# Writing out the engines' loops over the blocks in a gather, CIN and MLP kernel

## The chip, the cores and the metric

The kernel runs on one core of one Trainium2 chip. The metric is the device time of one execution in microseconds. The median of three runs before the change is 1300.88 us (1298.23 to 1301.72).

## What is computed

1024 samples have 39 categorical fields. Each field picks a row of 16 values from its own table, so that a sample becomes an array X0 of 39 x 16. Three layers of a compressed interaction network follow, then a small MLP:

```
e = stack([tbl_f[ids[:, f]] for f in range(39)], axis=1)    # B x 39 x 16
Xi = X0 = e
for W, b in layers:                                         # H = 128 outputs each
    Xi = einsum('hjk,bjd,bkd->bhd', W.reshape(H, 39, Fi), X0, Xi) + b
    res.append(Xi.sum(axis=2))
h = concat([concat(res), dense_ctx])                        # 384 + 16 features
y = relu(relu(h @ W_top1 + b_top1) @ W_top2 + b_top2) @ W_top3
```

## The kernel before, in words

The batch is cut into 8 blocks of 128 samples. A block has 128 x 16 = 2048 columns (sample, d), in 4 chunks of 512 columns or 16 tiles of 128. Every engine has its own program, and they meet only through semaphores. Each program is a hand-written order over 160 slots a block (16 tiles of 10 banks), in its function `block_of`. Work of later stages and of the next block is put between the slots at fixed numbers.

- SyncE (`chunk_inputs`, `shift`, lines 380 to 543) copies the block's rows into shifted and repeated forms and issues nearly all transfers.
- GpSimd (`block_of` from line 637, loop at L674) multiplies shifted by plain rows for layer 1 (L369), takes the low parts after ScalarE has made the high parts (L379), copies the cross rows of one unit by a transfer of its own (`cross_rows`), and gathers the table rows two blocks ahead, one indirect transfer a field (L572).
- TensorE (`block_of` from line 1112, loop at L1202) does for each slot three multiplications into one bank of PSUM (L1127, L1128, L1129: high by high, low by high, high by low parts), 512 columns each, and 384 in the last of a tile's ten banks. They make layer 2's products of the tile with four fields. Between them stand the units of layer 1 for the next chunk (L1042 to L1048), the sums over d for the third layer (L1070), and in slots 19 to 38 the 78 small multiplications of the third layer for the block before (L1078). Six banks go round in a ring: before it fills one, TensorE waits for its reader of six uses ago.
- ScalarE (`block_of` from line 746, loop at L823) reads five of each tile's ten banks, scaling each field's 128 columns by a per-row value (L761), and makes the high parts (L699).
- VectorE (`block_of` from line 899, loop at L997) reads the other banks with a running sum (L921, L919), and sums all terms of a tile up (L896). Its waits are set at lines 913 (its own last-but-one step), 915, and 917 (TensorE's bank). An operation that waits on two semaphores carries both, or one stands ahead of it as an instruction of its own.

Blocks are run in three ways. Block 0 and block 7 are always written out in the program, since their edges differ. The blocks between are the turns of a loop: blocks 1 to 6 on TensorE, VectorE and ScalarE (`Fori(1, BLOCKS - 1)`, six turns), blocks 1 to 5 on GpSimd and SyncE (`Fori(1, BLOCKS - 2)`, five turns), whose block 6 is written out as well. In a loop the number k of the block is in a register of the engine, and each semaphore value and address that depends on it is worked out by register instructions ahead of the operation:

```
with pe.Fori(1, BLOCKS - 1) as k:      # L1202
    block_of(k, False, True)
block_of(BLOCKS - 1, False, False)
```

`once(k)` is true where k is a plain number of Python and false for a register. It only chooses special cases of the first and the last block, and how an address is formed (lines 434 and 442). On SyncE, `next_ids`, `block_at` and the waits of `load_x0`, `load_x0_t` and `diagonal` take k as register or number.

Of the kernel before, what the change touches and what calls it, by code (L numbers as in the profile page):

```python
# [20 lines left out]
BLOCKS = B // BLOCK_ROWS  # L21
# [104 lines left out]
def cin_tower(nc, ids, dense_t, w0_fwd, w0_rev, w1, w2, b0, b1_rows, b2, ident, mask,  # L126
              w_top1, w_top1_dense, b_top1, w_top2, b_top2, w_top3, out, tables):
    with ExitStack() as ctx:
# [274 lines left out]
        def _(sp):  # L403
# [21 lines left out]
            def next_ids(k):  # L425

                if once(k) and k == 1:
                    for part in range(COPIES):
                        sp.wait_ge(emb_first_in[part], 16 * (PARTS[part + 1] - PARTS[part]))
                else:  # L430
                    sp.wait_ge(emb_in, 16 * F * (k - 1))
                src = ids[k] if once(k) else ids[bass.ds(k, 1)].rearrange("a p f -> (a p) f")
                sp.dma_start(ids_cur[:, :], src).then_inc(ids_in, 16)
# [65 lines left out]
            def chunk_inputs(k, c):  # L499

                chunk = CHUNKS * k + c
                last = once(k) and k == BLOCKS - 1
                sp.wait_ge(x0_in[c], x0_by(k, c))
                if not (once(chunk) and chunk < 2):
                    sp.nop(nofuse=True)
                    sp.wait_ge(z_set, UNITS * (chunk - 1))
                for g in range(COPIES):
                    sp.dma_start(x0_copies[F * g:F * (g + 1), c % 2, :],
                                 x0[0:F, CHUNK * c:CHUNK * (c + 1)]).then_inc(copies_in[c % 2], 16)
                sp.wait_ge(x0_twice_in[c], x0_by(k, c))  # L510
                sp.nop(nofuse=True)
                for t in range(UNITS):
                    shift(sp, k, c, t, range(COPIES))
                    if c == 0 and t in (1, 3, 5):
                        load_x0(k, 1 + t // 2)
                    if t == 1:
                        load_x0_t(k, c)
                    if t == 2:
                        diagonal(k if c > 0 else k - 1, (c - 1) % CHUNKS)
                    if once(chunk) and chunk == 1 and t in (3, 5):  # L520
                        load_x0(0, 2 + t // 4)
                    if c == CHUNKS - 1 and not last:
                        if t == 4:
                            store_rows(k + 1)
                        if t == 5:
                            store_by_d(k + 1)
                        if t == 6:
                            load_x0(k + 1, 0)
# [8 lines left out]
                chunk_inputs(0, c)  # L537
            next_ids(2)
            chunk_inputs(1, 0)
            with sp.Fori(1, BLOCKS - 2) as k:  # L540
                for c in range(1, CHUNKS):
                    chunk_inputs(k, c)
                next_ids(k + 2)
                chunk_inputs(k + 1, 0)
# [24 lines left out]
        def _(gp):  # L569
# [66 lines left out]
            def block_of(k, gathered, prepares, gathers):  # L636

                for p in range(SLOTS):
                    if prepares and p == (BY_D_AT if gathered == GATHERS_FIRST else BY_D_AT_0):
                        by_d(k + 1)  # L640
                    if once(k) and k == BLOCKS - 1 and p == TOP_HI_AT[0]:
                        clear_dense()
                    if once(k) and k == BLOCKS - 1 and p == TOP_LO_AT:
                        top_low()
                    for ahead, c, u in layer0_at(p):
                        if ahead == 0 or prepares:
                            pairs(gp, k + ahead, c, u)
                            cross_rows(k + ahead, c, u)
                    f, r = divmod(p - GATHER_FROM, GATHER_STEP)
                    if gathers and r == 0 and f >= 0:  # L650
                        if f == 0:
                            gp.wait_ge(rows_out, 16 * (k + 2))
                            gp.wait_ge(by_d_set, k + 2)
                            gp.wait_ge(ids_in, 16 * (k + 3))
                            gp.nop(nofuse=True)
                        gather(f)
                    f, r = divmod(p, GATHER_STEP)
                    if prepares and r == 0 and f + gathered < F:
                        if f == 0:
                            gp.nop(nofuse=True)  # L660
                        gather(f + gathered)
# [9 lines left out]
                if f == CROSS_FIRST:  # L671
                    cross_rows(0, 0, CROSS_AT)
            block_of(0, GATHERS_START, True, True)
            with gp.Fori(1, BLOCKS - 2) as k:  # L674
                block_of(k, GATHERS_FIRST, True, True)
            block_of(BLOCKS - 2, GATHERS_FIRST, True, False)
            block_of(BLOCKS - 1, 0, False, False)
# [9 lines left out]
        def _(act):  # L687
# [57 lines left out]
            def block_of(k, first, prepares):  # L745
                for p in range(SLOTS):
                    s, q = divmod(p, BANKS)
                    g = TILES * k + s
                    if once(k) and k == BLOCKS - 1 and p in TOP_HI_AT:
                        top_high(TOP_HI_AT.index(p))  # L750
                    if q in ACT_BANKS:

                        if q == ACT_BANKS[0] and s % TPC == 0:
                            act.wait_ge(x0_t_in[s // TPC % 2], x0_t_by(k, s // TPC))
                        n = ACT_BANKS.index(q)
                        if n == 0 and (s >= 2 or not first):
                            act.wait_ge(joined, JOINS * (g - 1))
                        act.wait_ge(bank_done, BANKS * g + q + 1)
                        for x in range(JB):
                            j = JB * q + x  # L760
                            ins = act.activation(terms[:, s % 2, :, JB * n + x],  # L761
                                                 ps_t[place_of("bank", p)][:, H * x:H * (x + 1)],
                                                 ACT.Copy, scale=x0_t[:, s, j:j + 1])
                        ins.then_inc(act_scaled, 1)
                    if p - 1 + SLOTS in Y_AT and not first:
                        store_y(k - 1, Y_AT.index(p - 1 + SLOTS))
                    if p == L2_FROM + L2_SLOTS and not first:
                        cin_features(k - 1)
                    if p - 1 in Y_AT:
                        if p - 1 == Y_AT[0] and not first:  # L770
                            act.wait_ge(l1_feat_set, k)
                        store_y(k, Y_AT.index(p - 1))
                    for ahead, c, u in layer0_at(p):
                        if ahead == 0 or prepares:
                            layer0(k + ahead, c, u)
# [44 lines left out]
            act.wait_ge(w1_split, W1_PIECES)  # L820
            act.wait_ge(w0_split, 2)
            block_of(0, True, True)
            with act.Fori(1, BLOCKS - 1) as k:  # L823
                block_of(k, False, True)
            block_of(BLOCKS - 1, False, False)

# [47 lines left out]
        def _(dve):  # L874
# [119 lines left out]
                if c == 1:  # L994
                    pairs(dve, 0, c, u)
            block_of(0, True, True)
            with dve.Fori(1, BLOCKS - 1) as k:  # L997
                block_of(k, False, True)
            layer0_bias(0)
            block_of(BLOCKS - 1, False, False)  # L1000
# [16 lines left out]
        def _(pe):  # L1017
# [181 lines left out]
            pe.wait_ge(w1_split, W1_PIECES)  # L1199
            block_of(0, True, True)  # L1200
            pe.wait_ge(w2_in, 16)
            with pe.Fori(1, BLOCKS - 1) as k:  # L1202
                block_of(k, False, True)
            block_of(BLOCKS - 1, False, False)

# [120 lines left out]
```

## Time and profile before

| what | value |
|---|---|
| median of three runs | 1300.88 us |
| profiled execution, its own time | 1302.08 us |
| span of the profiled execution | 1300.3 us |
| instructions in the span | 26523 |
| mean granted TensorE clock | 0.990 |
| TensorE busy (multiplications) | 1225.9 us, 94% |
| VectorE busy | 1121.9 us, 86% |
| ScalarE busy | 1032.3 us, 79% |
| GpSimd busy | 904.7 us, 70% |

The profile is one execution. PE is TensorE's multiplications, PEld its weight loads, DVE VectorE, ACT ScalarE, POOL GpSimd, SP SyncE. An engine's name with a q behind it is its sequencer, which reads register, branch and wait instructions; these are not counted as busy. The granted clock is TensorE's, as a share of full speed. A wait is put down to the last semaphore event that came before the instruction. "Issue" is idle time in which the engine waited for nothing that the profile shows. Multiplications overlap in the records, so the time from one start to the next is the better measure of their rate.

### The profile page before, as it was taken

What the parts mean: (1) busy time and instruction counts of PE and PEld (TensorE: products, weight loads), DVE (VectorE), ACT (ScalarE), POOL (GpSimd) and SP (SyncE); (2) the same over time, 40 slices, a digit from 0 to 9 for tenths busy, and PEclk for the clock granted to TensorE, in tenths of its full rate; (3) what the DMA queues carried; (4) which work ended last, traced back from release to release, by engine and by line L of the source; (5) the groups of instructions that cost most, each with busy time, mean ns of one, the idle gap of its engine ahead of it and who ended that gap; (6) DMA issues with size and microseconds to landing.
All of it is one profiled execution on the core that took longest, in us unless ns stands there. A gap on an engine that the chain in (4) does not pass through costs nothing. (4 is left out here: it accounts for less than half of the span.)

```text
span 1300.3 us, 26523 instructions
## 1 busy us (share of the span) xinstructions
PE 1225.9 (94%) x5812; PEld 980.2 (75%) x5812; DVE 1121.9 (86%) x2799; ACT 1032.3 (79%) x3023; POOL 904.7 (70%) x798
## 2 busy tenths in 40 slices
PE   0699999999999999999999998999999999999999
PEld 0367777878778877888778886888778788888676
DVE  0379999899988998899987999789988999989980
ACT  3168888799877888789887898789887999889872
POOL 7689778785887768786787769866787855535420
PEclk9989999999999999999999999999999999999999
DMA  7143342223322332223322333223422333211100
GB/s 241 31 90 83 79 83 66 56 75 80 79 62 51 78 81 65 63 55 91 77 64 47 84 80 67 66 53 81 82 65 48 78 78 84 61 50 44 38 17 1
DMA packets 161652, 90.17 MB, mean 69 GB/s; under 512 B 121594, under 2 KB 128334, under 8 KB 161233
## 3 DMA queue, kind: packets, MB, share of 16 engines
q1 hardware_dynamic: 149456, 83.25, 25.3%
q0 software_dynamic: 12032, 5.13, 3.1%
q8 instruction: 55, 0.90, 0.3%
q14 instruction: 109, 0.89, 0.2%
HBM read 21.20 MB, written 5.12 MB: 20 GB/s over the span
## 5 line engine op out<-in xcount | busy, mean ns | idle before, releaser
L761 ACT ACTIVATE terms<-ps_t,x_t 128x128 f32<-128x128 f32 x2560 | 849.6, 558 | 131.4 <-PE ps_t L1129 76.8
L921 DVE SCALAR_TENSOR_TENSOR dve_sum<-ps_t,x_t,dve_sum 128x128 f32<-128x128 f32 x1920 | 540.8, 343 | 59.5 <-PE ps_t L1129 54.0
L1127 PE MATMUL ps_t<-w_hi,x_hi 128*128 128x512 f32 (+1 forms) x1280 | 515.6, 403 | 19.0 <-issue 9.3
L1128 PE MATMUL ps_t<-w_lo,x_hi 128*128 128x512 f32 (+1 forms) x1280 | 502.4, 392 | 0.0
L1129 PE MATMUL ps_t<-w_hi,x_lo 128*128 128x512 f32 (+1 forms) x1280 | 501.7, 392 | 0.0
L379 POOL TENSOR_TENSOR z_lo<-z,z_hi 117x512 fp32r<-117x512 f32 (+1 forms) x216 | 280.7, 1300 | 247.9 <-ACT z_hi L699 246.1
L896 DVE TENSOR_REDUCE x<-terms 128x64 f32<-128x1408 f32 x256 | 411.8, 1609 | 0.0
L572 POOL DMA_INDIRECT emb<-in_tbl,ids_cur x273 | 266.9, 978 | 59.3 <-issue 44.5
L1127 PEld LDWEIGHTS ps_t<-w_hi,x_hi 128*128 128x128 f32 x1280 | 243.3, 190 | 78.8 <-issue 13.2
L1129 PEld LDWEIGHTS ps_t<-w_hi,x_lo 128*128 128x128 f32 x1280 | 243.2, 190 | 52.4
L1128 PEld LDWEIGHTS ps_t<-w_lo,x_hi 128*128 128x128 f32 x1280 | 244.1, 191 | 49.9
L369 POOL TENSOR_TENSOR z<-x_shifted,x_copies 117x512 f32<-117x512 f32 x215 | 280.0, 1302 | 1.2
L699 ACT ACTIVATE z_hi<-z 117x512 fp32r<-117x512 f32 x217 | 142.8, 658 | 47.7 <-POOL z L369 38.0
L921 DVE SCALAR_TENSOR_TENSOR terms<-ps_t,x_t,dve_sum 128x128 f32<-128x128 f32 x256 | 101.5, 501 | 0.0
L1078 PEld LDWEIGHTS ps_y<-y_sb,w_sb 128*128 128x128 f32 x624 | 91.0, 190 | 13.0 <-ACT y_sb L713 1.4
L1078 PE MATMUL ps_y<-y_sb,w_sb 128*128 128x128 f32 x624 | 92.3, 274 | 1.1 <-ACT y_sb L713 1.1
L1046 PE MATMUL ps_x<-z_hi,w_hi 117*128 117x512 f32 x186 | 78.9, 424 | 0.0
L1048 PE MATMUL ps_x<-z_lo,w_hi 117*128 117x512 f32 x186 | 73.2, 394 | 0.0
L1047 PE MATMUL ps_x<-z_hi,w_lo 117*128 117x512 f32 x186 | 73.2, 394 | 0.0
L921 DVE SCALAR_TENSOR_TENSOR dve_sum<-ps_t,x_t,b_sb 128x128 f32<-128x128 f32 x128 | 44.4, 347 | 30.5 <-PE ps_t L1129 30.3
L1070 PEld LDWEIGHTS ps_y<-x_diag,x 64*128 64x128 f32 x256 | 36.3, 186 | 24.3 <-issue 24.3
L1070 PE MATMUL ps_y<-x_diag,x 64*128 64x160 f32 x256 | 51.7, 322 | 0.7 <-DVE dve_sum L921 0.5
(147 smaller groups left out, 691.2 us busy)
## 6 DMA issues: line engine op xcount, KB each, us to landing
x_shifted<-x SPq DMA_DIRECT2D x651, 78.0 KB
x_copies<-x SPq DMA_DIRECT2D x93, 78.0 KB
emb<-in_tbl,ids_cur POOLq DMA_INDIRECT x273
x_diag<-rows_by_d SPq DMA_DIRECT2D x256, 9.8 KB
y_sb<-in_w SPq DMA_DIRECT2D x1, 2496.0 KB, 10.2
w_sb<-in_w SPq DMA_DIRECT2D x1, 2496.0 KB, 16.1
rows_by_d<-emb_by_d SPq DMA_DIRECT2D x8, 312.0 KB, 2.2
x_t<-rows_by_d SPq DMA_DIRECT2D x32, 78.0 KB, 2.2
```

Of the source, the lines that this page charges most:

```text
L369: eng.tensor_tensor(z[:, b, :], x0_shifted[:, place, :], x0_copies[:, c % 2, :], ALU.mult).then_inc(z_set, 1)
L379: eng.tensor_tensor(z_lo[rows, b, :], z[rows, b, :], z_hi[rows, b, :].bitcast(F32), ALU.subtract).then_inc(z_lo_set, 1)
L572: gp.indirect_dma_start(emb[:, D * f:D * f + D], None, tables[f], bass.IndirectOffsetOnAxis(ap=ids_cur[:, f:f + 1], axis=0)).then_inc(emb_ ...
L699: act.activation(z_hi[:, b, :], z[:, b, :], ACT.Copy).then_inc(z_hi_set, 1)
L761: ins = act.activation(terms[:, s % 2, :, JB * n + x], ps_t[place_of("bank", p)][:, H * x:H * (x + 1)], ACT.Copy, scale=x0_t[:, s, j:j + 1])
L896: dve.tensor_reduce(x2[:, s % 4, cols], terms[:, s % 2, cols, :], AX.X, ALU.add).then_inc(joined, 1)
L921: dve.scalar_tensor_tensor(to, t_j, x0_t[:, s, j:j + 1], b1_sb[:, :] if n == 0 else mine, ALU.mult, ALU.add).then_inc(dve_steps, 1)
L1070: ins = pe.matmul(to[:, Y_COLS * x:Y_COLS * (x + 1)], x2[rows, (s + x) % 4, :], x0_diag[rows, (s + x) % DIAG_RING, mine].rearrange("p b j ...
L1078: ins = pe.matmul(ps_y[:, 0:BLOCK_ROWS], w2_sb[:, j, :], y_sb[:, j, :], start=(j == 0), stop=(j == F - 1))
L1127: pe.matmul(ps, x1_hi[:, cols], w1_hi[:, js], start=True, stop=False)
L1128: pe.matmul(ps, x1_hi[:, cols], w1_lo[:, js], start=False, stop=False)
L1129: pe.matmul(ps, x1_lo[:, cols], w1_hi[:, js], start=False, stop=True).then_inc(bank_done, 1)
```

## The change

The loops of the five engines over the blocks become loops of Python, so that each block's instructions stand in the program one behind the other, with k as a plain number. Nothing else is changed: the order of the work on each engine, the buffers, the semaphores and their values are the same.

```diff
--- before.py
+++ after.py
@@ -537,7 +537,7 @@
                 chunk_inputs(0, c)
             next_ids(2)
             chunk_inputs(1, 0)
-            with sp.Fori(1, BLOCKS - 2) as k:
+            for k in range(1, BLOCKS - 2):
                 for c in range(1, CHUNKS):
                     chunk_inputs(k, c)
                 next_ids(k + 2)
@@ -671,7 +671,7 @@
                 if f == CROSS_FIRST:
                     cross_rows(0, 0, CROSS_AT)
             block_of(0, GATHERS_START, True, True)
-            with gp.Fori(1, BLOCKS - 2) as k:
+            for k in range(1, BLOCKS - 2):
                 block_of(k, GATHERS_FIRST, True, True)
             block_of(BLOCKS - 2, GATHERS_FIRST, True, False)
             block_of(BLOCKS - 1, 0, False, False)
@@ -820,7 +820,7 @@
             act.wait_ge(w1_split, W1_PIECES)
             act.wait_ge(w0_split, 2)
             block_of(0, True, True)
-            with act.Fori(1, BLOCKS - 1) as k:
+            for k in range(1, BLOCKS - 1):
                 block_of(k, False, True)
             block_of(BLOCKS - 1, False, False)
 
@@ -994,7 +994,7 @@
                 if c == 1:
                     pairs(dve, 0, c, u)
             block_of(0, True, True)
-            with dve.Fori(1, BLOCKS - 1) as k:
+            for k in range(1, BLOCKS - 1):
                 block_of(k, False, True)
             layer0_bias(0)
             block_of(BLOCKS - 1, False, False)
@@ -1199,7 +1199,7 @@
             pe.wait_ge(w1_split, W1_PIECES)
             block_of(0, True, True)
             pe.wait_ge(w2_in, 16)
-            with pe.Fori(1, BLOCKS - 1) as k:
+            for k in range(1, BLOCKS - 1):
                 block_of(k, False, True)
             block_of(BLOCKS - 1, False, False)
```

## Rows read from the trace of the kernel before

**Rows 1.** The page's busy table, whole span: engine, busy us (share) x instructions
```profile
PE 1225.9 (94%) x5812; PEld 980.2 (75%) x5812; DVE 1121.9 (86%) x2799; ACT 1032.3 (79%) x3023; POOL 904.7 (70%) x798
```
**Rows 2.** Table of waits: waiter <- waited for: us in total, times, longest
```profile
DVE dve_sum L921 <- PE ps_t L1129: 84.3, 110, 3.3
POOL z_lo L379 <- ACT z_hi L699: 246.1, 125, 10.1
...
PE ps_x L1044 <- DMA z_lo<-z_hi: 6.3, 9, 1.5
```
**Rows 3.** Timeline, PE, first L1127 of blocks 1 to 7: start, length [idle before]
```profile
215.84 0.39 PE L1127 MATMUL ps_t<-w_hi,x_hi 128*128 128x512 f32 x1
...
361.52 0.39 PE L1127 MATMUL ps_t<-w_hi,x_hi 128*128 128x512 f32 x1
...
513.40 0.49 PE L1127 MATMUL ps_t<-w_hi,x_hi 128*128 128x512 f32 x1 [2.42 <-issue]
...
663.11 0.49 PE L1127 MATMUL ps_t<-w_hi,x_hi 128*128 128x512 f32 x1 [2.25 <-issue]
...
812.99 0.49 PE L1127 MATMUL ps_t<-w_hi,x_hi 128*128 128x512 f32 x1 [2.25 <-issue]
...
962.89 0.49 PE L1127 MATMUL ps_t<-w_hi,x_hi 128*128 128x512 f32 x1 [2.35 <-issue]
...
1108.51 0.39 PE L1127 MATMUL ps_t<-w_hi,x_hi 128*128 128x512 f32 x1
```
**Rows 4.** Jump L1202, all, first, second: ns min/median/max, first and last start
```profile
L1202 PEldq COMPARE_BRANCH  x6: 76/4970/5110, 358.5 to 1105.7; - x6
...
L1202 PEldq COMPARE_BRANCH  x1: 244/244/244, 358.5 to 358.5; - x1
...
L1202 PEldq COMPARE_BRANCH  x1: 5110/5110/5110, 508.0 to 508.0; - x1
```
**Rows 5.** Timeline, PE, before and after the hole at the second jump
```profile
510.64 0.34 PE L1129 MATMUL ps_t<-w_hi,x_lo 128*128 128x384 f32 x1
...
514.53 0.63 PE L1127 MATMUL ps_t<-w_hi,x_hi 128*128 128x512 f32 x1
...
514.96 0.63 PE L1128 MATMUL ps_t<-w_lo,x_hi 128*128 128x512 f32 x1
```
**Rows 6.** Waits in 363.9 to 369.2 us, around the first jump
```profile
DVE dve_sum L921 <- PE ps_t L1129: 2.9, 1, 2.9
...
PE ps_t L1127 <- DVE dve_sum L921: 1.8, 1, 1.8
```
**Rows 7.** Low-clock stretches, first and fifth: us, busy per engine, PEclk, DMA
```profile
370.42:373.83 3.41, 3.41 (x11) 2.83 (x10) 3.41 (x10) 1.88 (x6) 3.08 (x4) 0.50 0.41 106
...
964.34:967.75 3.41, 3.41 (x9) 2.68 (x9) 0.57 (x3) 2.83 (x9) 2.18 (x3) 0.50 0.23 57
```
**Rows 8.** Timeline, PE, start of the third tile of blocks 1 and 7
```profile
233.42 0.40 PE L1048 MATMUL ps_x<-z_lo,w_hi 117*128 117x512 f32 x1
233.65 0.39 PE L1127 MATMUL ps_t<-w_hi,x_hi 128*128 128x512 f32 x1
...
1126.52 0.39 PE L1127 MATMUL ps_t<-w_hi,x_hi 128*128 128x512 f32 x1
```
**Rows 9.** VectorE's queue at L917, loop (520:655) and block 7 (1120:1230)
```profile
L917 DVEq ALU_OP  x59: 40/40/40, 522.0 to 654.5; - x59
...
L917 DVEq EVENT_SEMAPHORE  x59: 21/21/416, 1120.8 to 1229.2; - x59
```
**Rows 10.** Groups by line, PE: busy, mean ns, idle before and releasers
```profile
L1127 PE MATMUL ps_t<-w_hi,x_hi 128*128 128x512 f32 (+1 forms) x1280 | 515.6, 403 | 19.0 <-issue 9.3 <-ACT terms L761 6.2 <-DVE dve_sum L921 1.8
```
**Rows 11.** A wait of L917 and the operation behind it, block 7
```profile
L917 DVEq EVENT_SEMAPHORE  x1: 21/21/21, 1156.3 to 1156.3; - x1
...
1156.38 0.35 DVE L921 SCALAR_TENSOR_TENSOR dve_sum<-ps_t,x_t,dve_sum 128x128 f32<-128x128 f32 x1 [0.38 <-PE ps_t L1129]
```

## The prediction

> **What bounds the kernel now.** I read the page's busy table first. TensorE's multiplications cover 94% of the span and VectorE's work 86% [rows 1]. The table of waits says who is ahead of whom. VectorE waited 84.3 us in all for TensorE's bank products, and GpSimd 246.1 us for ScalarE [rows 2]. Those that supply TensorE and those that read its banks have time to spare, so the blocks' rate is TensorE's own, and only time in which TensorE stands or runs slowly can be won.
>
> So I looked for TensorE time that is not work, with the timeline at the first L1127 multiplication of each block [rows 3]. The differences of the starts are the block times: block 1 145.68 us (215.84 to 361.52), block 2 151.88, block 3 149.71, block 4 149.88, block 5 149.90, block 6 145.62. Blocks 1 to 6 are the six turns of one loop body on TensorE, with the same work in each, and yet block 1 is over 4 us shorter than its four followers. It is the only one whose head is not behind a backward jump. Block 6 also takes no gathers on GpSimd, so it isn't a plain comparison.
>
> The rows of the loop's own instructions (L1202) show the jump. Six COMPARE_BRANCH, of which the first took 244 ns, the second 5110 ns (the median of the six is 4970 ns), and the last, which falls through, 76 ns [rows 4]. The second was read at 508.0 us. The last multiplication already read started at 510.64 us, with 384 columns [rows 5]. Then TensorE stood for 2.42 us for "issue", which is nothing in the program, and went on at 513.40 [rows 3]. The four late jumps idle 2.42, 2.25, 2.25 and 2.35 us [rows 3]. At the first jump TensorE's own branch was short, but VectorE's loop has one too. VectorE stood 2.9 us there (the table names the bank product that came last, but that had long been done), and TensorE, with its banks unread, waited 1.8 us for it [rows 6].
>
> Each of the five holes drags a second cost behind it. A stretch of 3.41 us follows in which the granted clock is 0.50, the lower level of 1.2 GHz, while TensorE is busy all through it [rows 7]. In the second such stretch 512-column multiplications start 0.43 us apart (514.53, 514.96), and at the full clock 0.23 us apart (233.42, 233.65) [rows 5, 8].
>
> **The change part by part.**
>
> *TensorE's five backward jumps go.* The direct sum is by blocks. If blocks 2 to 5 run as block 1 does, they give back 6.20 + 4.03 + 4.20 + 4.22 = 18.65 us [rows 3]. The fifth slow stretch (the last line, [rows 7]) lies at the head of block 6 and costs 3.41 x (1 - 0.23/0.43) = 1.6 us more. Together 20.2 us. The same from below: idle 1.8 + 2.42 + 2.25 + 2.25 + 2.35 = 11.0 us [rows 3, 6], slow stretches 5 x 1.6 = 8.0, total 19.0. The missing 1.2 us is some 0.24 per hole: the record of the last multiplication reaches beyond the time when the next could have started (it lasts 0.34 us, [rows 5], and the full clock starts one of 512 columns every 0.23). I take the direct sum, 20.2, as it needs no model of the ends.
>
> *The other engines' jumps go.* VectorE stood 2.9 us at the first [rows 6]. From the second on TensorE's own hole and slow stretch cover that. With TensorE's hole alone gone it would surface as it did at the first jump, so it matters that both loops are written out. ScalarE's, GpSimd's and SyncE's jumps are covered by waits such as GpSimd's for ScalarE [rows 2], as block 2 shows: its one hole is the wait for VectorE. I cost them at nothing, and since they go too, no cover is needed.
>
> *The register arithmetic goes.* A stretch of the loop has 59 register additions at L917 at 40 ns, and a written-out stretch has none [rows 9]. They are read beside running VectorE work, and VectorE waits for TensorE anyway: nothing. If they were on the path, it would be a gain of 64 x 0.04 = 2.6 us a block, and block 7 would be that much shorter than block 1 in its shared part, which it isn't [rows 3, 8].
>
> *What comes in their place.* With constants the double wait of VectorE's first operation on a bank becomes an instruction of its own: 59 at L917 in 110 us of block 7 [rows 9], so 64 a block (four banks of each of sixteen tiles), at 21 ns. ScalarE and TensorE get some too. How much of it reaches TensorE is shown by block 7, which is already written out and whose first two tiles have the same work as block 1's. They take 18.01 us (1108.51 to 1126.52) against 17.81 (215.84 to 233.65) [rows 3, 8], so 0.20 more. Bounds: nothing, or 0.2 in each of blocks 2 to 6 and again in block 1, 1.2 us. I take 1.0, since block 7 is the nearest row to what the others become.
>
> *Fetching instructions.* Only longer straight code is added, and it is run once. The first turn of the loop and the written-out blocks 0 and 7 are run through for the first time as well, so their code too has to be brought while they run, and no "issue" wait of L1127 falls in them: all 9.3 us of it are the four jumps (2.42 + 2.25 + 2.25 + 2.35) [rows 3, 10]. Price by them: nothing. By the nearest row that shows a late fetch, the jump's, it would be 4.1 us for each that came late, which I keep as a rival.
>
> *Left as it is.* TensorE waited 6.3 us at nine places for GpSimd's copy of the cross rows [rows 2] and 6.2 us for ScalarE's reads of banks [rows 10], some 1.5 us a block together. They are what is late next. If straight GpSimd code, rid of its own register work, brought the copies in time, 0.7 us (6.3 / 9) in each of five blocks would be won, up to 3.5 us. I give it nothing, as the copy's place among the gathers stays.
>
> **Sum.** 20.2 - 1.0 = 19.2 us. The profiled execution took 1302.08 us with a span of 1300.3, so it would take 1282.9. It stands 1.2 us over the median of the three runs, 1300.88, which becomes 1281.7.
>
> **The rivals.**
>
> *A jump is cheap (nothing is won).* The rows have 244 and 76 ns as the short jumps and about 5 us as the long ones [rows 4]. If the long ones were only the sequencer held back by something else that stays (its queue full behind a busy array), only the branch itself would go, 5 x 0.24 = 1.2 us less the 1.0 for waits: 1300.7. Against it: the array stood idle for 2.42 us, and a full queue cannot idle it. Chance 0.03. The Trainium skill, page "Advanced Engine Details and Errata", section "Control Flow Timing", gives about 108 ns for compare-and-branch. By that figure alone five jumps would be worth 0.5 us, and the trace disagrees with it by its 4970 ns.
>
> *The written-out waits bind (slower).* On VectorE the wait for a bank is now a separate instruction in front of the operation. The place is the first operation on each bank, the released engine is TensorE through the ring of six banks. One in block 7 is read at 1156.3 us and its operation starts at 1156.38 [rows 11], 0.08 later. If all 64 a block were on TensorE's path, that is 5.1 us a block, 30.7 over six, less 20.2: 1311.4. It decides from 20.2 / 6 = 3.4 us a block, 42 of the 64 on the path. Against it: block 7 has them all and its first two tiles lose 0.2 us. Chance 0.04.
>
> *The holes are shared slack (half is won).* VectorE, ScalarE and GpSimd catch up while TensorE stands. Without holes a lag might build from block to block until the ring stops TensorE. VectorE is busy 86% of the whole span [rows 1], and more in the blocks, so the room is small. If only the slow stretches came back, 8.0 us, it is 1300.88 - 8.0 + 1.0 = 1293.9. If only block 1's rate slips by 1 us a block, 1286.7. Against it: VectorE still waits for TensorE in block 1, and GpSimd far more. Chance 0.08.
>
> *Fetches in the long code make new holes.* Three of 4.1 us: 1281.7 + 12.3 = 1294.0. Chance 0.03, as blocks 1 and 7 show none.
>
> **How the numbers follow.** The forecast has 0.82, and its own bounds are 1277.2 (the cross rows' 3.5 and the 1.0 for waits too) and 1283.4 (0.35 us a block more for waits). The range goes 1277.0 to 1286.7, down to all of the extra gain and up to a slip of 1 us a block. The runs themselves spread 1298.23 to 1301.72, which is inside that. A measurement of this kernel can tell about 0.3%, 3.9 us, from no change. Faster takes the forecast, the shared slack and the fetches: 0.93. Same takes the cheap jump: 0.03. Slower takes the waits: 0.04.
>
> **What the profile after would show.** Right: no COMPARE_BRANCH at the five loops but the one at the end; no "issue" wait of L1127 over 1 us; a granted clock of 1.00 from the start of block 0 to the end; first L1127 of consecutive blocks 145.5 to 146.0 us apart for blocks 1 to 5 and near 144 for block 6. Wrong: an "issue" hole in the middle of a block would speak for fetches; rising waits of TensorE for L921 or L761 from block to block for the shared slack; a first-two-tiles time well above 18.0 us in every block for the written-out waits; blocks still near 150 us with no holes for the cheap jump.

## The result and the profile after

The kernel after took a median of 1279.86 us (1278.81 to 1281.27, 4 runs) against 1301.3 (1298.23 to 1303.57, 4 runs). The ratio is 0.9843 with a 95% interval of 0.9821 to 0.9865, so 21.4 us or 1.6% came back. The forecast was 1281.7, with a range of 1277.0 to 1286.7. The profiled execution took 1281.27 us, with a span of 1279.4 against 1300.3.

The page, to be read against [rows 1], shows the same work in a shorter span. TensorE is busy 95% of it.

```profile
span 1279.4 us, 21701 instructions
...
PE 1217.3 (95%) x5812; PEld 973.2 (76%) x5812; DVE 1115.9 (87%) x2799; ACT 1033.4 (81%) x3023; POOL 905.3 (71%) x798
```

The timeline of TensorE at the first L1127 of blocks 1 to 7 answers to [rows 3]:

```profile
216.00 0.40 PE L1127 MATMUL ps_t<-w_hi,x_hi 128*128 128x512 f32 x1
...
361.70 0.39 PE L1127 MATMUL ps_t<-w_hi,x_hi 128*128 128x512 f32 x1
...
507.49 0.39 PE L1127 MATMUL ps_t<-w_hi,x_hi 128*128 128x512 f32 x1
...
653.23 0.39 PE L1127 MATMUL ps_t<-w_hi,x_hi 128*128 128x512 f32 x1
...
799.31 0.39 PE L1127 MATMUL ps_t<-w_hi,x_hi 128*128 128x512 f32 x1
...
945.07 0.39 PE L1127 MATMUL ps_t<-w_hi,x_hi 128*128 128x512 f32 x1
...
1088.98 0.39 PE L1127 MATMUL ps_t<-w_hi,x_hi 128*128 128x512 f32 x1
```

No row carries an idle time in brackets any more. The blocks last 145.70, 145.79, 145.74, 146.08, 145.76 and 143.91 us. From the first to the last of these rows are 872.98 us, against 892.67 before: 19.7 us came back here.

The group of L1127 answers to [rows 10]. The 9.3 us for "issue" are gone, VectorE's L921 has 0.2 us left of 1.8, and ScalarE's 6 us stay. (The 1.7 us for L881 are at the first block's start, where the kernel before had it too.)

```profile
L1127 PE MATMUL ps_t<-w_hi,x_hi 128*128 128x512 f32 (+1 forms) x1280 | 512.0, 400 | 8.0 <-ACT terms L761 6.0 <-DVE x_lo L881 1.7 <-DVE terms L921 0.2
```

The stretch from 80 to 1278 us (columns as in [rows 7]) has a granted clock of 1.00. None of the five slow stretches is left:

```profile
80.00:1278.00 1198.00, 1183.71 (x5720) 955.02 (x5718) 1091.03 (x2757) 1010.91 (x2966) 849.87 (x739) 1.00 0.29 66
```

The head of block 0, which starts at 74.4 us, is still slow. The kernel before had the lower clock there too, until 80.3 us. The row is of the kernel after:

```profile
74.30:80.30 6.00, 5.94 (x14) 4.71 (x15) 3.87 (x10) 4.03 (x10) 4.09 (x5) 0.50 0.29 60
```

VectorE's queue at L917 in the stretch of [rows 9] shows the exchange that was foreseen. No register addition is left, and there are 73 waits of their own:

```profile
L917 DVEq EVENT_SEMAPHORE  x73: 21/21/416, 521.7 to 654.2; - x73
```

They cost TensorE nothing there. The third tile of block 3 starts 17.81 us after its first (507.49 above), exactly what the loop's block 1 had [rows 3, 8]:

```profile
525.30 0.39 PE L1127 MATMUL ps_t<-w_hi,x_hi 128*128 128x512 f32 x1
```

Blocks 2, 5 and 6 are alike (17.8 us), but block 4 takes 18.15. Its first tile is 8.5 us long instead of 8.2, in both executions of the kernel after. In it VectorE's sum at L896 starts 0.36 us later than in block 3, ScalarE waits for that, and TensorE for ScalarE. Why VectorE is late there wasn't traced.

From the first L1127 of block 7 to the end are 191.8 us before and 190.5 after, another 1.3 us, in a block that was written out before too. There TensorE's last wait for GpSimd's cross rows was 1.46 us before and is 0.15 us after. The first row is of the kernel before, the second of the kernel after:

```profile
1216.87 0.50 PE L1044 MATMUL ps_x<-z_lo,w_lo 117*128 117x512 f32 x1 [1.46 <-DMA z_lo<-z_hi]
```

```profile
1196.12 0.50 PE L1044 MATMUL ps_x<-z_lo,w_lo 117*128 117x512 f32 x1 [0.15 <-DMA z_lo<-z_hi]
```

The head before block 1 is 0.2 us longer after (216.00 against 215.84). 19.7 + 1.3 - 0.2 is 20.8 us, the difference of the two spans (20.9 by the rounded figures of the pages).

### The profile page after: what moved, and what is told of

Its sections match the earlier page's. It is cut to its first block and busy times, and to the rows that moved or that the text cites. A ratio compares the mean times of both kernels' runs of the same rounds, so it can differ in the third digit from the quotient of the medians.

```text
span 1279.4 us, 21701 instructions
## 1 busy us (share of the span) xinstructions
PE 1217.3 (95%) x5812; PEld 973.2 (76%) x5812; DVE 1115.9 (87%) x2799; ACT 1033.4 (81%) x3023; POOL 905.3 (71%) x798
## 5 line engine op out<-in xcount | busy, mean ns | idle before, releaser
L921 DVE SCALAR_TENSOR_TENSOR dve_sum<-ps_t,x_t,dve_sum 128x128 f32<-128x128 f32 x1920 | 540.8, 343 | 62.1 <-PE ps_t L1129 58.0
L1127 PE MATMUL ps_t<-w_hi,x_hi 128*128 128x512 f32 (+1 forms) x1280 | 512.0, 400 | 8.0 <-ACT terms L761 6.0
L896 DVE TENSOR_REDUCE x<-terms 128x64 f32<-128x1408 f32 x256 | 412.0, 1610 | 0.0
L1127 PEld LDWEIGHTS ps_t<-w_hi,x_hi 128*128 128x128 f32 x1280 | 241.3, 188 | 67.0 <-ACT terms L761 12.8
L921 DVE SCALAR_TENSOR_TENSOR terms<-ps_t,x_t,dve_sum 128x128 f32<-128x128 f32 x256 | 101.7, 502 | 0.0
L921 DVE SCALAR_TENSOR_TENSOR dve_sum<-ps_t,x_t,b_sb 128x128 f32<-128x128 f32 x128 | 43.2, 338 | 13.4 <-PE ps_t L1129 13.4
```

Of the source, the lines that this page charges most:

```text
L896: dve.tensor_reduce(x2[:, s % 4, cols], terms[:, s % 2, cols, :], AX.X, ALU.add).then_inc(joined, 1)
L921: dve.scalar_tensor_tensor(to, t_j, x0_t[:, s, j:j + 1], b1_sb[:, :] if n == 0 else mine, ALU.mult, ALU.add).then_inc(dve_steps, 1)
L1127: pe.matmul(ps, x1_hi[:, cols], w1_hi[:, js], start=True, stop=False)
```

## The experiments

Each kernel was compared with runs of the kernel before on its own chip. Their medians were 1298.63 us for the first four experiments and 1300.02 for the next four. In the short diffs, a minus is the kernel after.

### TensorE's loop alone

```diff
-            for k in range(1, BLOCKS - 1):
+            with pe.Fori(1, BLOCKS - 1) as k:
                 block_of(k, False, True)
```

> The kernel after, with TensorE's loop alone put back. Theory (a late backward jump leaves TensorE without instructions until the loop's head is fetched, and the hole is followed by a stretch at the lower clock): the first jump is short, since the head is still at hand, and costs nothing now that VectorE doesn't jump there; the four later ones cost about 4.2 us each (2.6 of hole, 1.6 of slow clock), 16.7 us in all, so about 1296.5 us against 1279.9. Rival 1 (each jump costs the same, whatever is at hand): five times 4.2, 1300.8. Rival 2 (the holes came from VectorE's loop alone, TensorE's branch only waited for its own queue): 1280.

It took 1293.67 us, ratio to the kernel before 0.9947 (0.9927 to 0.9966). It is 5.0 us under the kernel before, where the kernel after is 21.4 under it, so this one loop costs some 16 us by the medians. By the profile it is 14.2: blocks 1 to 6 take 887.1 us together, and 873.0 in the kernel after. TensorE's jumps, as in [rows 4]:

```profile
L1202 PEldq COMPARE_BRANCH  x6: 76/4848/4928, 356.8 to 1098.2; - x6
```

The first took 239 ns, four took 4.8 to 4.9 us, and each of the four left a hole of about 2.2 us. The theory's 16.7 us were 2.5 over the profile's. The clock windows behind the four holes explain 1.6 of them (columns as in [rows 7]):

```profile
509.10:512.30 3.20, 3.20 (x9) 2.55 (x8) 1.13 (x4) 2.89 (x9) 2.07 (x3) 0.50 0.24 60
657.00:661.00 4.00, 3.46 (x15) 2.84 (x16) 3.50 (x10) 2.12 (x7) 2.10 (x3) 1.00 0.34 90
806.00:809.20 3.20, 3.20 (x8) 2.47 (x8) 1.47 (x6) 1.77 (x5) 1.27 (x2) 0.50 0.34 90
956.30:959.40 3.10, 3.10 (x9) 2.42 (x8) 1.60 (x6) 1.86 (x6) 1.50 (x2) 0.50 0.33 83
```

Behind the second hole the clock was 1.00. A slow stretch can follow a hole, but need not. The rest is in the holes, which made the last tile of their blocks 2.3 to 2.4 us longer (11.5 to 11.6 against 9.2), not 2.6.

### VectorE's loop alone

```diff
-            for k in range(1, BLOCKS - 1):
+            with dve.Fori(1, BLOCKS - 1) as k:
                 block_of(k, False, True)
```

> The kernel after, with VectorE's loop alone put back. Theory: each of its five jumps stops VectorE for about 3 us, TensorE's ring of banks fills, TensorE waits about 1.8 us for L921 and then runs 3.41 us at the lower clock, 3.6 us in all as at the first jump of the kernel before: five times, 18 us, so about 1298 us. Rival (VectorE's stops are absorbed by the ring, and the wait of 1.8 us at the first jump had another cause): 1280 to 1283.

It took 1296.49 us, ratio 0.9983 (0.9968 to 0.9998), 2.1 us under the kernel before, so this loop alone costs some 19 us by the medians. By the profile it is 16.6 (889.6 against 873.0). VectorE's jumps look different from TensorE's. Its branch records are short, and the time stands before the first new operation of the turn:

```profile
L997 DVEq COMPARE_BRANCH  x6: 55/63/63, 363.9 to 1107.7; - x6
...
517.16 0.35 DVE L921 SCALAR_TENSOR_TENSOR dve_sum<-ps_t,x_t,b_sb 128x128 f32<-128x128 f32 x1 [3.40 <-issue]
```

The ring does not absorb a stop of VectorE. The table of waits of this kernel shows what TensorE stood for it, in five places:

```profile
PE ps_t L1127 <- DVE dve_sum L921: 10.6, 5, 2.3
```

The windows where TensorE runs again show the lower clock in only two of five cases:

```profile
369.80:373.20 3.40, 3.40 (x11) 2.81 (x10) 3.40 (x10) 1.65 (x5) 3.06 (x4) 0.51 0.39 104
519.00:523.00 4.00, 3.99 (x19) 3.02 (x18) 4.00 (x12) 1.76 (x6) 3.67 (x4) 1.00 0.41 104
668.00:672.00 4.00, 3.99 (x19) 3.02 (x18) 4.00 (x12) 2.00 (x6) 3.66 (x4) 1.00 0.40 105
817.00:820.40 3.40, 3.40 (x10) 2.91 (x9) 3.40 (x9) 1.82 (x6) 3.10 (x3) 0.50 0.41 108
966.00:970.00 4.00, 4.00 (x19) 3.03 (x18) 4.00 (x12) 2.33 (x8) 3.66 (x5) 1.00 0.41 103
```

So 10.6 us are holes and about 3.3 slow stretches. The rest, some 2.7 us, is in the tile behind. It takes 10.5 us in the three blocks without a slow stretch, and 9.9 and 9.6 in the two with one; in the kernel after it is 9.6. In block 3 a weight load of L1127 waits once more for VectorE there (0.4 us), so VectorE, three microseconds late, is still behind.

### Both loops

```diff
+            with dve.Fori(1, BLOCKS - 1) as k:
...
+            with pe.Fori(1, BLOCKS - 1) as k:
```

> The kernel after, with both TensorE's and VectorE's loops put back and the other three written out. Theory: the two engines' stops lie over each other, so the sum isn't 16.7 + 18 but that of the kernel before: 3.6 at the first jump, 4.15 at each of four more, 20.2 us, about 1300 us, and all that the change gave is gone again but some 1 us. Rival (additive): 1314.

It took 1298.12 us, ratio 0.9996 (0.998 to 1.0011). The two costs lie over each other, and the gain of the change is gone with these two loops alone. One thing was not foreseen. TensorE's program is the same as with its loop alone, but here its first jump is long:

```profile
L1202 PEldq COMPARE_BRANCH  x1: 4290/4290/4290, 356.4 to 356.4; - x1
```

A second execution of the same kernel took 1297.39 us:

> The kernel with TensorE's and VectorE's loops put back, once more. Its TensorE program is line for line that with TensorE's loop alone, yet its first jump took 4290 ns there and 239 ns in the other. If that comes from where the code lies in the executed file, the first jump is long again; if from the moment of the execution, it may be short now. The number of slow stretches (1 in the first execution) should change freely.

```profile
L1202 PEldq COMPARE_BRANCH  x1: 244/244/244, 356.8 to 356.8; - x1
```

The first jump is short again in the same kernel. So its length belongs to the execution, not to the code or its place. TensorE's instruction queue q8 (see the hinted kernel below) goes with it. Where the first jump is long, as in the second execution of the kernel before, the queue has packets in the second turn (345 to 508 us). Where it is short, as in that kernel's first execution, it has none:

```profile
q8 instruction: 9, 0.15, 0.4%
```

### The other three loops

```diff
+            with sp.Fori(1, BLOCKS - 2) as k:
...
+            with gp.Fori(1, BLOCKS - 2) as k:
...
+            with act.Fori(1, BLOCKS - 1) as k:
```

> The kernel after, with the loops of SyncE, GpSimd and ScalarE put back and TensorE's and VectorE's written out. Theory: their jumps are hidden by their waits for other engines, and so is their register arithmetic: 1280 us, the same as the kernel after within 1 us. Rival (their code too gave part of the gain, above all GpSimd's through the cross rows): 1283 to 1285, with more than 0.7 us of wait for the cross rows at each block's end.

It took 1281.79 us, ratio 0.9861 (0.9836 to 0.9887), with over half of its interval in that of the kernel after. Its median is some 2 us over that kernel's in two other sets of runs, and its blocks 1 to 6 are together 0.5 us longer. Writing out these three loops is worth some 2 us by the medians and 0.5 by the profile, which these runs can't tell from nothing.

### Two blocks in a turn

```diff
-            for k in range(1, BLOCKS - 1):
+            with pe.Fori(1, BLOCKS - 1, 2) as k:
                 block_of(k, False, True)
+                block_of(k + 1, False, True)
```

> The kernel after, with TensorE's loop put back in another size: a turn holds two blocks, so there are three turns and two jumps. Theory (the jump must fetch the loop's head): with two blocks of code between head and jump, both jumps are long, 4 to 5 us in the records, and each costs 2.4 us of hole, and 1.6 more where a slow stretch follows: 5 to 8 us over the kernel after. Rival 1 (the first jump is always the cheap one): one long jump, 2.4 to 4 us over it. Rival 2 (the cost is by block, for instance of the register arithmetic, and not by jump): as with TensorE's loop of one block, some 14 us over it.

It took 1283.19 us, ratio 0.9874 (0.9842 to 0.9906), 3.7 us over the kernel after on the same chip. By the profile blocks 1 to 6 are 2.2 us longer (875.0 against 872.7); most of the rest is a late copy of cross rows in block 7, as told below. Both jumps are long (the third branch falls through). TensorE's idle time for them is 2.5 us in all:

```profile
L1202 PEldq COMPARE_BRANCH  x3: 83/3658/3967, 502.5 to 1086.1; - x3
...
PE ps_t L1127 <- issue: 2.5, 2, 1.4
```

No slow stretch followed either of the holes, which are shorter too, as the branches took 3.7 and 4.0 us rather than 4.9. That is below the 5 to 8 us expected, and the time alone would fit rival 1, which the records of two long branches rule out. Rival 2 is out by the time: the register arithmetic of all six blocks is still there, and the 14 us of the one-block loop are not.

### The loops kept, with a hint

Here a minus is the kernel before. VectorE's loop is changed in the same way.

```diff
-            with pe.Fori(1, BLOCKS - 1) as k:
+            with nc.Fori(1, BLOCKS - 1, engines=[pe.engine], hint_back_edge=True) as k:
                 block_of(k, False, True)
```

> The kernel before, all five loops kept, with a branch prefetch hint at the head of each turn of TensorE's and VectorE's loops, which names the closing branch. Theory (the holes are the fetch of the loop's head after the jump): the hint brings the code early, the branches take under 0.3 us, no hole of L1127 is left, and the time is that of the kernel after plus 0 to 2 us. Rival (the branch itself, or the wait for the queue to run empty, is what costs): no change, 1299 on this scale. Third way (the hint brings only the first block of the head): holes become shorter, 1285 to 1295.

It took 1282.76 us, ratio 0.9884 (0.9849 to 0.992), with all five loops in place. The hint is one instruction of 31 ns at the head of a turn, and the jumps now take 0.25 us at most:

```profile
L1202 PEldq BRANCH_PREFETCH_HINT  x6: 31/31/45, 210.2 to 940.9; - x6
...
L1202 PEldq COMPARE_BRANCH  x6: 88/223/252, 356.1 to 1085.3; - x6
```

What the long branch waited for is seen in the instruction queues. From 362 to 1080 us, the hinted kernel has one of them only, and the kernel before has both (first the hinted one, then before):

```profile
q14 instruction: 67, 0.55, 0.3%
```

```profile
q8 instruction: 35, 0.57, 0.4%
q14 instruction: 70, 0.57, 0.3%
```

Queue q8 goes silent while TensorE runs its loop, so it is TensorE's. Without the hint the whole body is brought anew in each turn behind a long jump. With the hint six turns run on what is there. The Trainium skill, page "Runtime: NRT & Kernel Launch", section "Instruction fetch mechanics", says that a taken branch out of the prefetched window forces a fetch before execution can go on. The trace agrees, with 35 fetches between 362 and 1080 us, from the first long jump on, against none. Behind the short jumps, hinted or not, the head ran without a fetch, though it lies a whole body back (nine packets of q8). In this experiment nothing else was changed on TensorE and VectorE, so the cause of TensorE's holes is shown, and not only argued. VectorE's stop goes too. Its first new operation of the third turn is on time again, where it had stood idle for 3.40 us with its loop alone:

```profile
508.93 0.35 DVE L921 SCALAR_TENSOR_TENSOR dve_sum<-ps_t,x_t,b_sb 128x128 f32<-128x128 f32 x1 [0.36 <-PE ps_t L1129]
```

That VectorE's stop is a fetch as well follows from the hint alone, as its packets can't be told apart in queue q14. The time is 3.3 us over the kernel after, where 0 to 2 were expected. By the two profiles blocks 1 to 6 are 2.0 us longer (874.7 against 872.7), as blocks 2 to 6 lose 0.4 us each in their second tile. Why wasn't traced.

### What is late next

```diff
-GATHERS_FIRST = -(-(SLOTS - GATHER_FROM) // GATHER_STEP)
+TAIL_AT = tuple(range(GATHER_FROM, SLOTS, 6))
+HEAD_AT = tuple(range(0, 20, 3)) + (20, 21, 23, 24, 26, 27, 29, 30, 32, 33, 35, 36, 38) + tuple(range(40, 73, 3))
+GATHERS_FIRST = len(TAIL_AT)
...
-                    f, r = divmod(p - GATHER_FROM, GATHER_STEP)
-                    if gathers and r == 0 and f >= 0:
+                    if gathers and p in TAIL_AT:
+                        f = TAIL_AT.index(p)
...
+                    if gathered == GATHERS_FIRST:
+                        f, r = (HEAD_AT.index(p), 0) if p in HEAD_AT else (0, 1)
```

> The kernel after, with GpSimd's 39 gathers of a block placed otherwise: 8 in the last 48 slots (every sixth) where 16 stood, 13 in slots 20 to 38, where TensorE has the third layer's extra work, and 18 in slots 0 to 18 and 40 to 72. Theory (what is late next are the cross rows and ScalarE's read behind a GpSimd that the gathers hold up; block 6, without gathers, is 1.8 us shorter): up to 1.8 us in each of blocks 1 to 5, 5 to 9 us in all, 1271 to 1275. Rival (block 6 is shorter for another reason, or the gathers are late in their new place): 1279 to 1283.

It took 1274.53 us, ratio to the kernel before 0.9818 (0.9782 to 0.9855), and is the fastest of all, 4.9 us under the kernel after on the same chip. Most waits for the cross rows are gone. The table of waits names three, 1.8 us in all (L1049 here is L1044 there; the kernel after has nine, 8.2 us in all):

```profile
PEld ps_x L1049 <- DMA z_lo<-z_hi: 1.8, 3, 0.9
```

The last tiles of its blocks 1 to 5 take 8.24 us, as block 6's do everywhere. A part is given back: the eighth tile, in which the last gathers stand, is 0.9 to 1.2 us longer. In block 2 TensorE waits 0.9 us there for ScalarE's read of a bank; why ScalarE is late wasn't traced. So blocks 1 to 5 gained 0.3 to 0.8 us each, not 1.8, block 0 gained 2.5, and block 6 lost 1.1.

### The kernels after and before, once more

> The kernel after once more, unchanged, as the measure for the other three on the same chip: 1280 within 2 us.

It took 1279.47 us, ratio 0.9851 (0.9818 to 0.9883), 20.6 us under the kernel before on this chip. No slow stretch lies between 80 us and the end in its profile either.

> The kernel before, unchanged, in another profiled execution. Question: are the short first jump and the slow stretch behind every hole properties of the kernel, or of one execution? If of the kernel: TensorE's first jump 0.24 us, five stretches of 3.41 us at granted clock 0.50, block 2 near 151.9 us. If of the execution: fewer stretches, as the two kernels with loops put back showed 3 and 1, and a time below the 1302 of the first.

This execution of the kernel before took 1300.27 us, where another on the same chip took 1305.35, and it differs from the one that the prediction rests on. TensorE's first jump was long:

```profile
L1202 PEldq COMPARE_BRANCH  x1: 4864/4864/4864, 359.0 to 359.0; - x1
```

So there were five holes for "issue", where the first execution had four and a wait for VectorE:

```profile
PE ps_t L1127 <- issue: 11.4, 5, 2.5
```

Only three of them were followed by a slow stretch, and block 1 is 148.18 us long, as the hole of the first jump falls before the first L1127 of block 2. On one chip the kernel before spread over 1295.27 to 1302.34 us in seven runs, and the kernel after over 1278.50 to 1280.39 in four. A stretch that stays away doesn't give back its whole 1.6 us here. In this execution the first two tiles of a block took 19.5 us with a stretch (blocks 3 and 4) and 18.3 without (blocks 2 and 5), since the second tile is then 10.0 instead of 9.6 us long. That is 1.2 us a stretch. With TensorE's loop alone it was 1.6 (19.5 and 17.9). So five stretches would make some 6 of the 7 us of spread; that they do wasn't shown.

## Why the prediction was right, point by point

- **What bounds the kernel.** Right. The third to sixth tiles of a block take 12.67, 11.09, 9.14 and 9.15 us before and after, whichever engines have loops. What the loops changed is in the tiles at the jumps.
- **TensorE's jumps, 20.2 us.** The four late holes, the one wait for VectorE and the five slow stretches of the profiled execution all went, and 19.7 us came back between the starts of block 1 and block 7. The 0.5 us short are the blocks that came out at 145.7 to 146.1 rather than 145.68. The number rested on one execution, which had five slow stretches. In the other five executions with a one-block loop and no hint there were one to three. A single profile gave the cost at its upper end, and the 1.6 us a stretch should have been given a range down to nothing. Against the second execution of the kernel before, with three stretches, blocks 1 to 6 give back 18.3 us (891.05 less 872.74 in the second execution of the kernel after), so the sum of 20.2 was partly luck.
- **"Each of the five holes drags a second cost behind it."** True of that execution, and wrong as a rule. Behind 4 holes with TensorE's loop alone there were 3 slow stretches, behind 5 with VectorE's there were 2, behind 2 with pairs there was none.
- **"It is the only one whose head is not behind a backward jump."** Right as an argument, and lucky in its number. In the second execution block 1 contains a hole in its last tile, and would have made a bad yardstick.
- **The other engines' jumps.** Right for both parts. VectorE's loop alone costs 17 us, so the change had to take both, and SyncE's, GpSimd's and ScalarE's cost some 2 us by the medians, and perhaps nothing. That TensorE's hole and slow stretch cover VectorE's stop is true where a stretch comes. Where it stays away with both loops in place, the second tile takes 10.0 to 10.5 us instead of 9.6.
- **Register arithmetic at nothing.** Right within what can be told: with three engines' arithmetic back the median is some 2 us up, and with all five's and a hint 3.3 us, which may be partly this.
- **What comes in their place, 1.0 us.** This term was mis-sized. It measured 0.0 in five of the six blocks, whose first two tiles take 17.8 us and not 18.0. Block 4's 0.34 us, if they belong here, are all that there is. Block 7 is slow there by itself, still 18.1 us in the kernel after. It was the nearest row for the form of the code, but not for the work around it.
- **Fetching, at nothing.** Right. 46 packets of q8 in straight order cost no wait of L1127, where the 55 of the kernel before came with four holes of TensorE.
- **The cross rows, at nothing.** The sum missed 1.3 us here, in block 7. The transfer for the last of them took 5.4 us from its issue to its use against 6.7 before. In the other kernels it ranged from 5.1 to 7.3. It cost most with two blocks in a turn, where a slow stretch followed that wait. In three executions of written-out code it was 5.1 to 5.4. By loops the executions part cleanly: the five without TensorE's loop have 5.1 to 5.8 us, the seven with it 6.2 to 7.3. So the change probably had a part in it, though block 7's own code stayed. How is open. The wait is real in blocks 1 to 5, and the gathers make it, as their move showed.
- **The rivals.** The cheap jump is out by the hinted kernel: the same branch, a quarter of a microsecond, and no hole. The written-out waits bind nowhere. Shared slack shows nowhere: blocks 1 to 5 stay within 0.4 us of each other. No new hole by fetches appeared.
- **The signs in the profile after.** Nearly all came: no branch of the loops, no "issue" wait of L1127, block 6 at 143.9 us. Two did not come as stated. The clock was to be 1.00 from the start of block 0, and is 0.50 until 80 us, as before. Blocks 1 to 5 were to last up to 146.0 us, and block 4 has 146.08.

So the account of the two executions closes: 19.2 us forecast, plus 1.0 for the waits that were charged, less 0.5 for the blocks that fell short (0.34 of it in block 4), plus 1.3 for block 7, less 0.2 for the head before block 1, is 20.8, the difference of the spans. The medians differ by 21.4, 2.2 more than forecast.

## What to carry to other kernels

Compare the first turn of a loop with the later ones, and a loop's blocks with written-out ones of the same work. A difference at the head of a turn, with idle time for "issue" and a COMPARE_BRANCH of microseconds instead of 0.1 to 0.25 us, was the fetch of the loop's head on TensorE. On VectorE the branch took 0.06 us all the same, and only the 3 us before its first new operation showed the stop. Most of these waits are put down to TensorE. Write out, or hint, the loops of the engine that bounds the kernel and of every engine on which it waits within a few microseconds, and check each alone: here writing out three loops without TensorE's and VectorE's gave 0.5 us, adding one of these two gave 2.1 or 5.0 us, and only both gave 21. Before costing a stall with what follows it, look at a second execution.

## What the runs showed of the hardware that was not expected

- The length of a loop's first backward jump is not fixed. The kernel before had 0.24 us in one execution and 4.86 in another, and the kernel with two loops 4.29 and 0.24. All later jumps of a one-block loop without a hint took 4.5 to 5.3 us, but for the last, which falls through. What decides it is open.
- The granted clock fell to 0.50 for 3.41 us behind some idle times of TensorE of 1.5 to 2.5 us, and not behind others of the same length (2.31 us with VectorE's loop alone). Behind the jumps' holes there were 5 stretches for 5 holes, 3 for 5, 3 for 4, 2 for 5, 1 for 5, 2 for 5, and none for 2, in seven executions.
- A prefetch hint of 31 ns let TensorE run the turns of a whole block's body with no instruction fetch at all between 362 and 1080 us, where the same body without it was fetched anew from the first long jump on. In the turn behind a short first jump it wasn't fetched either.
